# Node attributes for the layer-3 edges: gathered once, a stage earlier, into resident columns

**Profile.** How to read it: one execution, slowest core, us unless ns; L and a number is a source line. 1 busy time by engine, 2 the same in 40 slices (tenths; PEclk the granted TensorE clock), 3 DMA queues, 4 the chain that set the end, 5 groups by cost and what they waited for, 6 DMA issues and landing times. The chain is left out here.

```text
span 5399.0 us, 116506 instructions
## 1 busy us (share of the span) xinstructions
PE 4005.7 (74%) x29310; PEld 3537.5 (66%) x29310; DVE 4300.8 (80%) x13362; ACT 2793.8 (52%) x8236; POOL 3115.4 (58%) x2653
## 2 busy tenths in 40 slices
PE   4765888888888888877878755676788477775776
PEld 4664667677777776766677754666787466674665
DVE  6886999999999999987776648999533387776998
ACT  5775555555555555548975535666322133334666
POOL 1112888888888888860025546666455477773232
PEclk8786898888888888889998976656777588777899
DMA  7997111111111111106643336777444233335555
GB/s 204 204 201 154 34 39 31 38 32 38 31 35 35 35 35 35 24 9 204 224 129 63 64 42 226 244 243 244 84 56 54 33 42 43 43 39 158 195 194 174
DMA packets 671979, 541.37 MB, mean 100 GB/s; under 512 B 355764, under 2 KB 526076, under 8 KB 671406
## 3 DMA queue, kind: packets, MB, share of 16 engines
q1 hardware_dynamic: 585630, 463.38, 30.8%
q0 software_dynamic: 86032, 73.97, 9.5%
HBM read 291.83 MB, written 245.21 MB: 99 GB/s over the span
## 5 line engine op out<-in xcount | busy, mean ns | idle before, releaser
L309 ACT ACTIVATE d_H<-d_X,d_shift,d_rstd 128x96 f32<-128x96 f32 (+2 forms) x2352 | 905.4, 463 | 526.3 <-DVE d_shift L304 524.7
L490 PE MATMUL d_psV<-K,d_H 128*96 128x128 f32 (+1 forms) x1568 | 308.7, 330 | 605.4 <-ACT d_H L309 604.1
L699 POOL DMA_INDIRECT e_X<-x,e_index x392 | 440.9, 1125 | 492.3 <-DMA e_index<-idx 366.3
L1652 ACT COPY e_OT<-e_psZ 128x512 f32<-128x512 f32 (+1 forms) x980 | 535.1, 582 | 244.1 <-PE e_psZ L1764 235.5
L1872 DVE TENSOR_TENSOR e_prod<-e_T,e_ak 128x2048 f32<-128x2048 f32 x294 | 654.4, 2281 | 4.7 <-issue 4.4
L1895 DVE TENSOR_REDUCE e_R<-e_prod 128x32 f32<-128x2048 f32 x294 | 653.1, 2278 | 0.0
L490 PEld LDWEIGHTS d_psV<-K,d_H 128*96 128x96 f32 (+1 forms) x1568 | 186.6, 147 | 689.2 <-ACT d_H L309 548.6
L1630 POOL TENSOR_TENSOR e_outer_v<-e_ak 128x1024 f32<-128x1024 f32 x294 | 607.8, 2467 | 0.7 <-PE e_psZ L1764 0.7
L1607 POOL TENSOR_TENSOR e_outer_p<-e_XA 128x1024 f32<-128x1024 f32 x294 | 570.0, 1967 | 7.4 <-PE e_psZ L1764 5.6
L250 DVE BATCH_NORM_STATS2 d_bn<-d_X 128x6 f32<-128x160 f32 (+1 forms) x1568 | 414.9, 313 | 145.1 <-POOL d_X L562 64.0
L1777 PE MATMUL e_psU<-e_OT,W 128*64 128x128 f32 x7840 | 457.9, 277 | 0.5 <-ACT e_OT L1652 0.5
(11 more groups left out here) (233 smaller groups left out, 11322.6 us busy)
## 6 DMA issues: line engine op xcount, KB each, us to landing
d_X<-x SPq DMA_DIRECT2D x388, 320.0 KB, 6.3
x<-d_Y SPq DMA_DIRECT2D x194, 320.0 KB, 7.9
p<-d_Y SPq DMA_DIRECT2D x97, 384.0 KB
d_Pt<-p SPq DMA_DIRECT2D x97, 384.0 KB
t<-e_zero SPq DMA_DIRECT2D x97, 320.0 KB
d_T<-t SPq DMA_DIRECT2D x97, 320.0 KB
out<-d_Y SPq DMA_DIRECT2D x97, 320.0 KB
e_EQ<-same SPq DMA_DIRECT2D x388, 64.0 KB
```

Source lines behind the costliest of these rows:

```text
L309: return nc.scalar.activation(out_ap, in_ap, ACT.Relu, bias=self.shift[0:n, b, q:q + 1], scale=self.rstd[0:n, b, q:q + 1])
L490: nc.tensor.transpose(psV[0:96, b % 2, q * n:(q + 1) * n], H[0:n, b, q // 2, at:at + 96], ident[0:n, 0:n])
L699: return pool.indirect_dma_start(out=out_ap, out_offset=None, in_=tab, in_offset=bass.IndirectOffsetOnAxis(ap=index, axis=0))
L1652: nc.scalar.copy(OT[:, t.slot % 2, h, :, 0:n], psZ[:, (h + 1) % 2, :].rearrange("p (c q) -> p c q", c=4)[:, :, 0:n]).then_inc(q["half_out" ...
```

**Old kernel.**

| what | value |
|---|---|
| time, median of 3 | 5410.82 us (5408.38 to 5412.49) |
| profiled execution: its time | 5400.72 us |
| profiled execution: its span | 5399.0 us |
| busy: PE / DVE / ACT / POOL | 74% / 80% / 52% / 58% of the span |
| layer-0 edge stage: first GpSimd work, last of ScalarE | 493.0 us, 2421 us |
| dense stage of layer 1: ScalarE's first and VectorE's first of the next stage | 2438.6 us, 2766.4 us |
| layer-3 edge stage: VectorE's first and last | 4280.6 us, 4870.5 us |

**Reference program.**

```python
xs, xv = node_input[:, :S], node_input[:, S:]            # normalised node rows
x1 = l1(x, node_attr, Ws_l1_a) + l1(x, node_crystal_attr, Ws_l1_c)   # fctp_scalar_attr, scalars and vectors
weight = silu(edge_length_embedded @ W_fc1) @ W_fc2
g = x1[edge_src]                                          # rows of the source nodes
edge_feat = concat(w0*gs*e_s, w3*dot(gv, e_v), w1*gs*e_v, w2*gv*e_s)
agg = segment_sum(edge_feat, edge_dst) / 4.0
m = l2(agg, node_attr) + l2(agg, node_crystal_attr)       # attributes of the destination node
o = l3(m, sym_mask)                                       # and its mask
out = C_S * self_connection + C_X * o
```

**Change tried.** Early in the layer-0 edge stage the index tables are loaded whole into a resident tile IX. During the dense stage of layer 1 GpSimd gathers the attributes of both ends of every edge into a resident tile ATT, 196 indirect DMAs with no waits between them. At the start of the layer-3 edge stage VectorE makes four resident columns (AA) of them: two of the source, and two of the destination times the mask. For each tile VectorE then copies two elements per row into the ring AM and two into the ring NA, and the two gathers of the tile go.

```diff
--- before.py
+++ after.py
@@ -143,6 +143,8 @@
         WLs = outer.enter_context(nc.sbuf_tensor("WLs", [96, 2 * S], F32))
         WLv = outer.enter_context(nc.sbuf_tensor("WLv", [96, 2 * V], F32))
         EV = outer.enter_context(nc.sbuf_tensor("EV", [P, tiles, 3], F32))
+        IX = outer.enter_context(nc.sbuf_tensor("IX", [P, 2, tiles, 2], I32))
+        ATT = outer.enter_context(nc.sbuf_tensor("ATT", [P, 2, tiles, 3], F32))
         ident = K[:, K_IDENT:K_IDENT + P]
         lower = K[:, K_LOWER:K_LOWER + P]
         junk = K[:, K_JUNK:K_JUNK + 1]
@@ -356,6 +358,8 @@
                 turned, s_out, v_out = sem(f"{tag}_turned"), sem(f"{tag}_s_out"), sem(f"{tag}_v_out")
                 product, summed = sem(f"{tag}_product"), sem(f"{tag}_summed")
                 pair_used = sem(f"{tag}_pair_used")
+                if kind == 1:
+                    att_set, att_in = sem("att_set"), sem("att_in")
                 if kind >= 2:
                     gates, gated, residual_ready, part_a = (sem(f"{tag}_{n}") for n in ("gates", "gated", "residual_ready", "part_a"))
                 block = ph.enter_context(nc.Block())
@@ -536,6 +540,18 @@
                                 nc.gpsimd.tensor_tensor(early[0:n, b % 2, :, 0:n], eq[0:n, b, :, 0:n],
                                                         repeat(lower[0:n, 0:n], 1, 2), ALU.mult).then_inc(ix["masked"], 1)
                         sweep(pool, groups, full_groups, last_parts, STORE, step)
+
+                if kind == 1:
+                    @block.gpsimd
+                    def _(pool):
+                        nc.gpsimd.memset(ATT[:, :, :, :], 0.0).then_inc(att_set, 1)
+                        pool.wait_ge(att_set, 1)
+                        for k in range(tiles):
+                            n = P if k < full_tiles else last_edges
+                            for a in (SRC, DST):
+                                pool.indirect_dma_start(out=ATT[0:n, a, k, :], out_offset=None, in_=nattr,
+                                                        in_offset=bass.IndirectOffsetOnAxis(ap=IX[0:n, a, k, a:a + 1], axis=0)).then_inc(att_in, 16)
+                        pool.wait_ge(att_in, 32 * tiles)
 
                 if kind >= 2:
                     @block.gpsimd
@@ -1237,8 +1253,8 @@
                     return ph.enter_context(nc.psum_tensor(f"{tag}_{name}", shape, F32))
                 e = EdgePhase(ph, tag, x3, SRC, DST, t3, D, (EA4, EA16), (FILTER - 2, SUM - 2, ADD - 5, ADD))
                 norm = Norm(ph, tag, 1)
-                NA, ND, AM = sb("NA", [P, NB, 3]), sb("ND", [P, NB, 3]), sb("AM", [P, NB, 2])
-                na_in, nd_in, el_in = ring_sems(f"{tag}_na_in"), ring_sems(f"{tag}_nd_in"), ring_sems(f"{tag}_el_in")
+                NA, AM, AA = sb("NA", [P, NB, 2]), sb("AM", [P, NB, 2]), sb("AA", [P, tiles, 4])
+                el_in, attributes, na = ring_sems(f"{tag}_el_in"), sem(f"{tag}_attributes"), sem(f"{tag}_na")
                 HE, HT, VT = sb("HE", [P, NB, S + D]), sb("HT", [P, NB, P]), sb("VT", [96, NB, P])
                 FCR1, L1S = sb("FCR1", [P, 100]), sb("L1S", [P, 2 * S])
                 pad_zeroed, padded = sem(f"{tag}_pad_zeroed"), sem(f"{tag}_padded")
@@ -1254,14 +1270,8 @@
 
                 @block.sync
                 def _(sp):
-                    def index_used(sp, t):
-                        if positive(t.turn):
-                            sp.wait_ge(e.rows_in[t.slot], t.turn * 16)
-                        if positive(t.turn):
-                            sp.wait_ge(na_in[t.slot], t.turn * 16)
-
-                    def step(tile):
-                        e.loads(sp, tile, index_used, (q["z_ready"], q["dot"]), q["z_turned"])
+                    def step(tile):
+                        e.loads(sp, tile, rows_used(e), (q["z_ready"], q["dot"]), q["z_turned"])
                         t = tile(TURN - 2)
                         if t:
                             n, b = t.rows, t.slot
@@ -1281,23 +1291,6 @@
                         t = tile(ADD)
                         if t:
                             e.add_rows(pool, t, q["result"])
-                        t = tile(STATS)
-                        if t:
-                            n, b = t.rows, t.slot
-
-                            if positive(t.n - (NB - 1)):
-                                pool.wait_ge(q["mix_out"], t.n - (NB - 1))
-                            pool.sem_inc(e.passed, 1)
-                            gather(pool, NA[0:n, b, :], nattr, e.index[0:n, b, SRC:SRC + 1]).then_inc(na_in[b], 16)
-                        t = tile(Z_OUT)
-                        if t:
-                            n, b = t.rows, t.slot
-
-                            pool.wait_ge(e.uniq_in[t.slot], (t.turn + 1) * 16)
-                            if positive(t.n - (NB - 1)):
-                                pool.wait_ge(q["am"], t.n - (NB - 1))
-                            pool.sem_inc(e.passed, 1)
-                            gather(pool, ND[0:n, b, :], nattr, e.uniq[0:n, b, DST:DST + 1]).then_inc(nd_in[b], 16)
                     sweep(pool, tiles, full_tiles, last_edges, ADD, step)
                     pool.wait_ge(e.added, 16 * tiles)
 
@@ -1309,6 +1302,12 @@
                     dve.wait_ge(pad_zeroed, 1)
                     nc.vector.tensor_copy(FCR1[0:10, :], w("fcr1")).then_inc(padded, 1)
                     nc.vector.tensor_copy(L1S[S:P, :], w("l1_s")).then_inc(padded, 1)
+                    nc.vector.tensor_copy(AA[:, :, 0:2], ATT[:, 0, :, 0:2]).then_inc(attributes, 1)
+                    nc.vector.tensor_tensor(AA[:, :, 2:4], ATT[:, 1, :, 0:2], repeat(ATT[:, 1, :, 2], 2, 2), ALU.mult).then_inc(attributes, 1)
+                    dve.wait_ge(attributes, 2)
+
+                    def attr(t):
+                        return AA[0:t.rows, bass.ds(t.n, 1), :].rearrange("p a c -> p (a c)")
 
                     def root_steps(t, *steps):
 
@@ -1323,11 +1322,15 @@
                             norm.statistics(dve, tn, [e.X[0:tn.rows, tn.slot, 0, :]])
                         if tr:
                             n, b = tr.rows, tr.slot
-                            dve.wait_ge(nd_in[tr.slot], (tr.turn + 1) * 16)
                             if positive(tr.n - (NB - 1)):
                                 dve.wait_ge(q["result"], tr.n - (NB - 1))
-                            nc.vector.tensor_scalar(AM[0:n, b, :], ND[0:n, b, 0:2], ND[0:n, b, 2:3], None, ALU.mult)\
-                                .then_inc(q["am"], 1)
+                            nc.vector.tensor_copy(AM[0:n, b, :], attr(tr)[:, 2:4]).then_inc(q["am"], 1)
+                        tq = tile(MIX)
+                        if tq:
+                            n, b = tq.rows, tq.slot
+                            if positive(tq.n - (NB - 1)):
+                                dve.wait_ge(q["mix_out"], tq.n - (NB - 1))
+                            nc.vector.tensor_copy(NA[0:n, b, :], attr(tq)[:, 0:2]).then_inc(na, 1)
                         if tf:
 
                             n, b = tf.rows, tf.slot
@@ -1349,7 +1352,7 @@
                             nc.vector.tensor_reduce(DT[0:n, b], VE[0:n].rearrange("p i u -> p u i"), AX_X, ALU.add).then_inc(q["dot"], 1)
                         if tx:
                             n, b = tx.rows, tx.slot
-                            dve.wait_ge(na_in[tx.slot], (tx.turn + 1) * 16)
+                            dve.wait_ge(na, tx.n + 1)
                             dve.wait_ge(q["part_a"], tx.n + 1)
                             if positive(tx.n - (NB - 1)):
                                 dve.wait_ge(q["z_ready"], tx.n - (NB - 1))
@@ -1423,7 +1426,7 @@
                         t = tile(MIX_OUT)
                         if t:
                             n, b = t.rows, t.slot
-                            act.wait_ge(na_in[t.slot], (t.turn + 1) * 16)
+                            act.wait_ge(na, t.n + 1)
                             act.wait_ge(q["mixed"], t.n + 1)
                             if positive(t.n - 1):
                                 act.wait_ge(q["mix_out"], t.n - 1)
@@ -1561,7 +1564,7 @@
                     "xa_turned", "xat_out", "laid", "maps", "products", "u1", "piece", "dve_piece", "vv_product", "vv_part", "vv_sum",
                     "half_turned", "half_out", "used", "ut_out", "folded", "u0")}
                 t3_zero, pe_passed = sem("t3_zero"), sem("e0_pe_passed")
-                ev_set, ev_in = sem("ev_set"), sem("ev_in")
+                ev_set, ev_in, ix_in = sem("ev_set"), sem("ev_in"), sem("ix_all_in")
                 block = ph.enter_context(nc.Block())
 
                 @block.sync
@@ -1584,8 +1587,13 @@
                     sp.dma_start(EV[:, 0:full_tiles, :], ea[0:full_tiles * P, EA3:EA64].rearrange("(t p) c -> p t c", p=P)).then_inc(ev_in, 16)
                     if tiles > full_tiles:
                         sp.dma_start(EV[0:last_edges, full_tiles, :], ea[full_tiles * P:E, EA3:EA64]).then_inc(ev_in, 16)
```

(5 more changed lines are left out.)

**Forecast.** The prediction took GpSimd's four indirect DMAs, 5.78 us per layer-3 tile, as the bound. It summed 5411 - 74 (layer-3 edges) + 13 (index loads) + 3 (contention) = 5353 us and predicted 5352 us, 5322 to 5388.

**After the run.** The kernel needs nearly the same time, 0.43% more.

The changed kernel took 5434.67 us (median of 5, 5430.19 to 5439.08), the kernel before 5410.82 us in the same comparison (5407.92 to 5414.78). The ratio is 1.0043, with a 95% interval of 1.0032 to 1.0055, so the change costs about 24 us.

What follows compares the result with a forecast made beforehand.

Steps and rivals of the forecast that it cites:

- the estimate of VectorE's new period: Layer-3 edges: VectorE's work about 4.6 us per tile plus some 0.4 us idle, so a period near 5.0 us.
- a gain of 74 us: Layer-3 edges: 0.75 us saved on each of 98 tiles, about 74 us back.
- a term put at nothing without a reason: Layer-3 edges, VectorE's idle time: 0.31 us wait for ND goes, some 0.4 us stays, no other idle time counted.
- The bound that the prediction named for the kernel before: Layer-3 edges: GpSimd's four indirect DMAs with their issue, together 5.78 us per tile, set the period.
- The costs in the earlier stages: Layer-0 edges delayed about 13 us by index loads; layer-1 dense stage charged 3 us for contention from the gathers.
- Two index loads in 8-byte pieces: Load queue before the layer-0 edges: two such loads delay that stage by about 13 us.
- The gathers in the dense stage of layer 1: 196 gathers, 247 us on GpSimd, fit beside ScalarE's about 328 us; 3 us added for contention.
- The rival in the prediction: Layer-3 edges: TensorE and VectorE, passing accumulators, hold 5.6 us; with stretched dense stage and loads 5441 us; chance of slower 0.06.

**Why the prediction was wrong.**

**The main cause.** The change took two of GpSimd's four transfers per tile out of the layer-3 edge loop, as forecast, and left VectorE to set the pace; but VectorE's code for that loop is loaded anew in each turn of six tiles (44 transfers of 8 KB in 320 us), and the change happened to move the head of the loop to two instructions before the end of a block of 128. VectorE then waits for two blocks, one after the other, 2.9 and 2.6 us per turn, and nothing hides it any more. With VectorE's program moved by ten instructions (ten one-column memsets ahead of the loop) and no other line changed, these transfers ended, the turn fell from 36.51 to 30.93 us, and the kernel from 0.43% slower than the one before to 0.72% faster (ratio 0.9928, 0.9911 to 0.9944). The 5.58 us are 61 us over 11 turns: without the stands the change pays. Moved by 128 instructions it was 0.40% slower again.

**The step that failed** was the estimate of VectorE's new period, 4.6 us of work and some 0.4 us of small idle times, 5.0 us a tile, for a gain of 74 us. These two terms were nearly right: with the program moved by ten instructions a tile takes 30.93 / 6 = 5.16 us, of which VectorE is busy 91.7%, or 4.73 us. What failed is a term put at nothing without a reason. In the kernel before VectorE was idle 1.25 us of each tile's 5.76 us; the wait for the attributes, 0.31 us, was to go, 0.4 us was to stay, and the other 0.5 us was dropped. Nearly all of that is the stand, which stood in the list of groups from which the forecast was made, before VectorE's first instruction of a turn:

```profile
L250 DVE BATCH_NORM_STATS2 e_bn<-e_X 128x6 f32<-128x160 f32 x69 | 22.1, 320 | 33.4 <-issue 33.4
```

These 33.4 us in 400, 0.48 us a tile, were not slack left by GpSimd: they were a cost of VectorE's own that GpSimd's pace covered, 3.0 us once per turn, and the change made it 5.5 us. So the turn became 31 + 5.5 = 36.5 us, above the 34.6 us of GpSimd's four transfers. The Trainium skill says in "Runtime: NRT & Kernel Launch", section "Instruction fetch mechanics", that a taken branch to code outside what an engine holds stalls on a fetch; the trace agrees, with 2.9 us at the branch and code transfers in each turn.

**What hid it before.** With 18 instructions put ahead of VectorE's loop in the kernel before, its stand grew to the same 5.4 us and the time did not change (ratio 1.0002, 0.9992 to 1.0011); with 30 the stand went away and the time did not change either (1.000, 0.999 to 1.001), since VectorE then waited 45.9 us in 320 for the attributes of the destination nodes. The bound that the prediction named for the kernel before, four transfers of 5.78 us a tile together, was right, and both runs show it.

**The costs in the earlier stages** were right. Two index loads in 8-byte pieces ahead of the layer-0 edges were put at 13 us, and the stage began 12.9 us later; with them moved behind that stage the kernel took about 17 us less by the ratios, which come from two chips. The gathers in the dense stage of layer 1, put at 3 us, cost nothing (19.40 us a turn against 19.39).

**The rival in the prediction**, TensorE and VectorE holding the period near 5.6 us by their accumulators, is refuted: with the program moved by ten instructions the tile took 5.16 us, with VectorE busy 91.7%. Its time, 5441 us, came close to the measured one for another reason.

**How the 24 us come about.** From the start of the layer-3 edges to the start of the last dense stage the profiled kernel takes 7 us longer (614.1 against 606.9 us), though 74 us less had been forecast. Eleven turns add 1.90 us each, 21 us. The tiles outside the loop, in straight code, run faster, and from the first result to the last the stage is 6.4 us shorter for all that. But at the end 13.4 us are given back: from the start of VectorE's last result to that of the last stage it is 30.7 us and was 17.3; the prediction had no term for this. The timeline of GpSimd in the changed kernel shows why:

```profile
4883.15 1.55 POOL L719 DMA_INDIRECT t<-e_R,e_uniq  x1 [2.74 <-DVE e_R L1416]
4887.74 1.55 POOL L719 DMA_INDIRECT t<-e_R,e_uniq  x1 [3.04 <-issue]
4892.04 1.55 POOL L719 DMA_INDIRECT t<-e_R,e_uniq  x1 [2.74 <-DMA t<-e_R,e_uniq]
4896.30 1.55 POOL L719 DMA_INDIRECT t<-e_R,e_uniq  x1 [2.71 <-DMA t<-e_R,e_uniq]
4900.60 1.55 POOL L719 DMA_INDIRECT t<-e_R,e_uniq  x1 [2.74 <-DMA t<-e_R,e_uniq]
4904.99 1.48 POOL L719 DMA_INDIRECT t<-e_R,e_uniq  x1 [2.84 <-DMA t<-e_R,e_uniq]
```

Each scatter-add waits for the one before it to land, 4.3 us apart, and VectorE, whose last result is at 4885.0 us, has left it five behind. This tail is read from the trace; no run took it away. With the program moved by ten instructions the stage took 550.0 us, 57 us less than in the kernel before, and the tail was still 31 us long: it is most of what is missing of the 74 us even there. In the changed kernel as it was, the stage's 7 us and the load queue's 13 us make 20 of the 24 us; the other 4 were not placed, and lie within the interval of the ratio, which is 17 to 30 us.

**What to carry to other kernels.**

An idle time put down to "issue" that comes once per turn of a loop, always at its head, is a cost of that engine, even while another engine sets the pace; add it to the engine's work before you call the engine the next limit. When a change takes a bound away from an engine whose loop is long, compare where the loop's code lies in both programs, by the count of instructions between the stands, and try the same program moved by a few instructions before you judge the idea. Look also at what stays serial at the end of the stage: faster work ahead of a chain of transfers is partly given back there, as some 13 us were here.

**What the runs showed of the hardware.**

VectorE takes its code in blocks of 128 instructions (transfers of 8 KB; the stands in a turn lie at instructions 2, 130 and 258, in the kernel before at 20). The head of the loop lies 108 instructions into a block in the kernel before and 126 in the changed one, counted back from the first of these places. Turns of 328 and 344 instructions that reach into four blocks were loaded anew in every turn, with a stand of 2.9 us at the branch and a second one at the end of the head's block: 2.6 us when two instructions lie between, 0.7 us when 20 do. The same turns moved so that three blocks hold them were not loaded again: 0.3 us at the branch, and no code transfer in 320 us. How many blocks the engine holds, and why five transfers go with each turn of four blocks, the runs do not settle.
